# Pipelined attention, one-pass layernorm statistics and moved gate computation in an eight-core transformer block

## The edit

Stage 1: the mean, subtraction, square and sum become two `bn_stats` on half rows and one `bn_aggr`; the normalisation subtracts and scales in one instruction straight from x, so the x buffer is released there. The gate leaves stage 1: only the router's logits are kept, and `emit_gates(h)` computes the gate of tile h after head h of the first query chunk, on VectorE and ScalarE. Stage 3: pL has four buffers instead of two, and pO shares the first two; the context matmul of a tile is issued three tiles behind its logits matmul (`DEPTH`). The reciprocal and cast of the sums on VectorE become Ln and Exp(-x) on ScalarE.

```diff
-                EMIT("v", lambda e, slot=slot: e.reduce_sum(
-                    st1[:, 0:1], x_sb[:, slot * D:(slot + 1) * D], axis=AX.X, negate=True))
-                DR("v")
-                EMIT("v", lambda e: e.tensor_scalar_mul(st1[:, 0:1], st1[:, 0:1], 1.0 / D))
-                DR("v")
-                vxc = EMIT("v", lambda e, slot=slot: e.tensor_scalar_add(
-                    xc[:, :], x_sb[:, slot * D:(slot + 1) * D], st1[:, 0:1]), "tV")
-                x_slot_free[slot] = ("tV", vxc)
-                DR("v")
-                EMIT("v", lambda e: e.tensor_mul(sq[:, :], xc[:, :], xc[:, :]))
-                DR("v")
-                vvar = EMIT("v", lambda e: e.reduce_sum(st1[:, 1:2], sq[:, :], axis=AX.X), "tV")
+                EMIT("v", lambda e, slot=slot: e.bn_stats(
+                    bs_t[:, 0:6], x_sb[:, slot * D: slot * D + 512]))
+                EMIT("v", lambda e, slot=slot: e.bn_stats(
+                    bs_t[:, 6:12], x_sb[:, slot * D + 512:(slot + 1) * D]))
+                DR("v")
+                vvar = EMIT("v", lambda e: e.bn_aggr(ba_t[:, :], bs_t[:, :]), "tV")
                 W("s", "tV", vvar)
-                EMIT("s", lambda e: e.activation(st1[:, 2:3], st1[:, 1:2], AF.Ln,
-                                                 bias=eps_t[:, 0:1], scale=1.0 / D))
+                EMIT("s", lambda e: e.activation(st1[:, 2:3], ba_t[:, 1:2], AF.Ln,
+                                                 bias=eps_t[:, 0:1], scale=1.0))
                 DR("s")
                 vrstd = EMIT("s", lambda e: e.activation(st1[:, 3:4], st1[:, 2:3], AF.Exp,
                                                          scale=-0.5), "tS")
                 W("v", "tS", vrstd)
                 if last_tr is not None:
                     W("v", "tT", last_tr)
-                vxn = EMIT("v", lambda e: e.tensor_scalar_mul(xnb[:, :], xc[:, :], st1[:, 3:4]), "tV")
+                DR("v")
+                vxn = EMIT("v", lambda e, slot=slot: e.tensor_scalar(
+                    xnb[:, :], x_sb[:, slot * D:(slot + 1) * D],
+                    ba_t[:, 0:1], st1[:, 3:4], op0=ALU.subtract, op1=ALU.mult), "tV")
+                x_slot_free[slot] = ("tV", vxn)
...
-                vpb2 = EMIT("v", lambda e, lg=lg: e.tensor_add(lg, pb2[:, 0:E], br_t[:, :]), "tV")
+                vpb2 = EMIT("v", lambda e, j=j: e.tensor_add(
+                    lg_all[:, j * E:(j + 1) * E], pb2[:, 0:E], br_t[:, :]), "tV")
                 bank_done("v", "pb2", "tV", vpb2)
...
-            pL = [a2.enter_context(nc.psum_tensor("pL0", [128, 512], F32)),
-                  a2.enter_context(nc.psum_tensor("pL1", [128, 512], F32))]
+            pL = [a2.enter_context(nc.psum_tensor("pL%d" % i, [128, 512], F32))
+                  for i in range(4)]
             pC = [a2.enter_context(nc.psum_tensor("pC0", [65, 512], F32)),
                   a2.enter_context(nc.psum_tensor("pC1", [65, 512], F32))]
             pB = a2.enter_context(nc.psum_tensor("pB", [64, 512], F32))
-            pO = [a2.enter_context(nc.psum_tensor("pO0", [128, 512], F32)),
-                  a2.enter_context(nc.psum_tensor("pO1", [128, 512], F32))]
+            pO = [pL[0], pL[1]]
...
+            def emit_gates(j):
...
+                EMIT("v", lambda e, lg=lg: e.reduce_max(rs1[:, 0:1], lg, axis=AX.X, negate=True))
+                DR("v")
...
+                vnm2 = EMIT("v", lambda e, u=u: e.reduce_max(
+                    rs1[:, 1:2], u, axis=AX.X, negate=True), "tV")
+                W("s", "tV", vnm2)
+                DR("s")
+                vexp = EMIT("s", lambda e, lg=lg, eg=eg: e.activation(
+                    eg, lg, AF.Exp, bias=rs1[:, 0:1], scale=1.0), "tS")
+                W("v", "tS", vexp)
...
+                EMIT("v", lambda e, j=j, p_=p_: e.tensor_scalar_mul(
+                    gates[:, j * E:(j + 1) * E], p_, rs1[:, 3:4]), "tV")
...
+            DEPTH = 3
...
-                        lb = lctr % 2
...
-                        W("t", gate[0], gate[1])
...
+                    for i in range(nt_ + DEPTH):
+                        if i < nt_:
+                            t = i
+                            qv0 = max(0, 128 * t - 512 * qc)
+                            lb = lctr % 4
+                            lctr += 1
+                            lbn = "pL%d" % lb
+                            bank_wait("t", lbn)
+                            vlg = EMIT("t", lambda e, t=t, qc=qc, hp=hp, hb=hb, qv0=qv0, lb=lb:
...
+                            vex = EMIT("s", lambda e, t=t, qv0=qv0, lb=lb: e.activation(
+                                pT[:, 512 * t + qv0: 512 * (t + 1)],
+                                pL[lb][:, qv0:512], AF.Exp, scale=0.125), "tS")
...
+                        if i >= DEPTH:
+                            t = i - DEPTH
+                            qv0 = max(0, 128 * t - 512 * qc)
+                            gv = gate_vals[t]
+                            W("t", gv[0], gv[1])
+                            if t == 0:
+                                bank_wait("t", cpn)
+                            vpv = EMIT("t", lambda e, t=t, h=h, hp=hp, qv0=qv0,
+                                       first=(t == 0), last=(t == nt_ - 1):
+                                       e.matmul(pC[hp][:, qv0:512],
+                                                v_sb[:, t * NH * 65 + 65 * h: t * NH * 65 + 65 * h + 65],
+                                                pT[:, 512 * t + qv0: 512 * (t + 1)],
+                                                start=first, stop=last), "tT")
+                            pv_reads[t] = vpv
...
-                    bank_wait("v", cpn)
-                    DR("v")
-                    EMIT("v", lambda e, hp=hp: e.reciprocal(rrow_f[:, :], pC[hp][64:65, :]))
-                    DR("v")
-                    vrb = EMIT("v", lambda e: e.tensor_copy(rrow_b[:, :], rrow_f[:, :]), "tV")
-                    W("t", "tV", vrb)
+                    bank_wait("s", cpn)
+                    DR("s")
+                    EMIT("s", lambda e, hp=hp: e.activation(rrow_f[:, :], pC[hp][64:65, :], AF.Ln))
+                    DR("s")
+                    vrb = EMIT("s", lambda e: e.activation(rrow_b[:, :], rrow_f[:, :], AF.Exp,
+                                                           scale=-1.0), "tS")
+                    bank_done("s", cpn, "tS", vrb)
+                    W("t", "tS", vrb)
...
+                    if qc == 0:
+                        emit_gates(h)
```

More of the change, by code:

```diff
@@ L95, in build_nc @@
         eps_t = ctx.enter_context(nc.sbuf_tensor("eps_t", [128, 1], F32))
+        lg_all = ctx.enter_context(nc.sbuf_tensor("lg_all", [128, NT * E], F32))
+        rt8 = ctx.enter_context(nc.sbuf_tensor("rt8", [128, 6 * E], F32))
+        rs1 = ctx.enter_context(nc.sbuf_tensor("rs1", [128, 8], F32))
         wr_sb = ctx.enter_context(nc.sbuf_tensor("wr_sb", [128, ND * E], BF16))
@@ L121, in build_nc @@
             x_sb = a1.enter_context(nc.sbuf_tensor("x_sb", [128, 2 * D], F32))
-            xc = a1.enter_context(nc.sbuf_tensor("xc", [128, D], F32))
             xnb = a1.enter_context(nc.sbuf_tensor("xnb", [128, D], BF16))
-            sq = a1.enter_context(nc.sbuf_tensor("sq", [128, D], F32))
+            bs_t = a1.enter_context(nc.sbuf_tensor("bs_t", [128, 12], F32))
+            ba_t = a1.enter_context(nc.sbuf_tensor("ba_t", [128, 2], F32))
             st1 = a1.enter_context(nc.sbuf_tensor("st1", [128, 8], F32))
-            rt8 = a1.enter_context(nc.sbuf_tensor("rt8", [128, 6 * E], F32))
-            rs1 = a1.enter_context(nc.sbuf_tensor("rs1", [128, 8], F32))
             w_sb = a1.enter_context(nc.sbuf_tensor("w_sb", [128, ND * D], BF16))
@@ L209, in build_nc @@
                 bank_wait("v", "pb2")
[L210 to L215, removed]
-                vpb2 = EMIT("v", lambda e, lg=lg: e.tensor_add(lg, pb2[:, 0:E], br_t[:, :]), "tV")
-                bank_done("v", "pb2", "tV", vpb2)
-                DR("v")
-                EMIT("v", lambda e, lg=lg: e.reduce_max(rs1[:, 0:1], lg, axis=AX.X, negate=True))
-                DR("v")
-                EMIT("v", lambda e, lg=lg, ind=ind: e.tensor_scalar(
-                    ind, lg, rs1[:, 0:1], 0.0, op0=ALU.add, op1=ALU.is_ge))
-                DR("v")
[L224 to L244, removed]
+                vpb2 = EMIT("v", lambda e, j=j: e.tensor_add(
+                    lg_all[:, j * E:(j + 1) * E], pb2[:, 0:E], br_t[:, :]), "tV")
+                bank_done("v", "pb2", "tV", vpb2)
                 DR("v")
@@ L362, in build_nc @@
             pv_reads = {}
+            gate_vals = {}
             wo_waited = False
+            def emit_gates(j):
+                lg = lg_all[:, j * E:(j + 1) * E]
+                eg = rt8[:, 1 * E:2 * E]
+                ind = rt8[:, 2 * E:3 * E]
+                ind2 = rt8[:, 3 * E:4 * E]
+                u = rt8[:, 4 * E:5 * E]
+                p_ = rt8[:, 5 * E:6 * E]
+                DR("v")
```

(79 more changed lines are left out.)

## The computation

```python
xn = layernorm(x)                                  # eps 1e-5
q, k, v = xn @ wq, xn @ wk, xn @ wv                # 16 heads of 64
logits = einsum('bqhd,bkhd->bhqk', q, k) / sqrt(64)  # causal mask
attn = einsum('bhqk,bkhd->bqhd', softmax(logits), v).reshape(B, S, 1024) @ wo
r = xn @ Wr + br                                   # router, 8 experts
gate = softmax(where(top2_mask(r), r, -inf))
h = relu(einsum('td,edh->teh', xn, W1) + b1)       # hidden 4096
y = einsum('teh,ehd->ted', h, W2) + b2
out = x + attn + einsum('ted,te->td', y, gate)
```

## The kernel as it stood

| | |
|---|---|
| median of 3 runs | 6476.63 us (6476.5 to 6479.64) |
| profiled execution: own time, span of its slowest core | 6476.61 us, 6475.0 us |
| busy over the span | PE 4654.7 us (72%), DVE 1700.5 (26%), ACT 708.1 (11%) |
| exponential of the logits (L388), ACT | 640 instructions, 341.2 us |
| reciprocal of the sums (L414), DVE | 64 instructions, 214.5 us |
| q projection starts, first exponential in the chain of waits | 215.33 us, 437.51 us |
| output projection of the last chunk ends | about 2185 us |
| granted TensorE clock, 600 to 2080 us; 2400 to 4000 us | 0.50 to 0.54; 1.00 |
| PE busy, the same two stretches | 678 of 1480 us; 1414 of 1600 us |
| PE busy and clock, 2160 to 2180 us (output projection) | 12.0 of 20 us; 0.67 |
| activation table loads up to 2100 us | 1 |

### One profiled run, no edit

The page is one execution under the profiler, slowest core; times in us unless marked ns, Lnnn a source line. Parts: engine busy times, 40 slices in busy tenths (PEclk is TensorE's granted clock), DMA queues, the critical chain, the costliest instruction groups (busy, mean ns, idle before and its releaser), DMA issues.

```text
span 6475.0 us, 53916 instructions; the slowest of 8 cores (6462.2 to 6475.0 us)
## 1 busy us (share of the span) xinstructions
PE 4654.7 (72%) x19528; PEld 1875.3 (29%) x19528; DVE 1700.5 (26%) x2571; ACT 708.1 (11%) x1249; POOL 94.6 (1%) x116
## 2 busy tenths in 40 slices
PE   0563444445444488888988889889988888888883
PEld 0220101001111133333433333333433333333331
DVE  6324222221111122222222222222222222222222
ACT  0111111221222000000000000000000000000000
POOL 0000000000000000000000000000000000000000
PEclk9975555555555699999999999999999999999996
DMA  2120000000000312122212221222122212221203
GB/s 60 20 52 0 0 0 0 0 0 0 0 0 0 68 30 33 30 36 33 33 27 39 33 33 26 40 33 33 27 40 33 33 28 39 33 33 27 40 14 104
DMA packets 113593, 179.93 MB, mean 28 GB/s; under 512 B 4160, under 2 KB 70080, under 8 KB 113088
## 3 DMA queue, kind: packets, MB, share of 16 engines
q0 software_dynamic: 105616, 142.72, 13.7%
q1 hardware_dynamic: 7728, 33.75, 1.6%
HBM read 306.58 MB, written 12.58 MB: 49 GB/s over the span
## 4 chain that ended last, share of the span: by engine, by line
PE 72%; DVE 11%; issue 8%; ACT 5%; DMA 2%; DVEq 1%; ACTq 0%; SPq 0%; POOL 0%; POOLq 0%
PE pH L576 28%; PE pY L622 28%; PE pC L406 5%; ACT pT L388 5%; PE pL L378 5%; DVE rrow_f L414 3%; DVE hT L599 3%; PE pb L260 2%; PE pO L445 1%; PE pY L630 1%; DMA x_sb<-x 1%; DVEq L69 1%; DVE pT L395 1%; PE pb L299 1%; PE pB L419 1%
## 5 line engine op out<-in xcount | busy, mean ns | idle before, releaser
L576 PE MATMUL pH<-xnT,w1r 128*128 128x512 bf16 x8192 | 1823.7, 381 | 435.8 <-DVE hT L599 393.1
L622 PE MATMUL pY<-w2q,hT 128*128 128x512 bf16 x8192 | 1794.1, 379 | 57.0 <-DVE hT L599 57.0
L576 PEld LDWEIGHTS pH<-xnT,w1r 128*128 128x128 bf16 x8192 | 787.6, 98 | 1465.7 <-issue 563.6
L622 PEld LDWEIGHTS pY<-w2q,hT 128*128 128x128 bf16 x8192 | 789.5, 98 | 1053.6 <-issue 122.8
L648 DVE SCALAR_TENSOR_TENSOR acc<-pY,gates,acc 128x512 f32<-128x512 f32 x1024 | 721.7, 746 | 1192.1 <-PE pY L622 819.0
L599 DVE TENSOR_SCALAR hT<-pH,b1sb 128x512 bf16<-128x512 f32 x512 | 360.8, 746 | 1893.6 <-PE pH L576 1893.6
L406 PE MATMUL pC<-pT,v_sb 128*65 128x512 bf16 (+3 forms) x640 | 347.0, 542 | 630.0 <-ACT pT L388 350.1
L593 ACT ACTIVATE hT<-pH,b1sb 128x512 bf16<-128x512 f32 x512 | 324.1, 684 | 3855.3 <-PE pH L576 3855.3
L388 ACT ACTIVATE pT<-pL 128x512 bf16<-128x512 f32 (+3 forms) x640 | 341.2, 533 | 1375.8 <-PE pL L378 1375.8
L378 PE MATMUL pL<-qT,kT 64*128 64x512 bf16 (+3 forms) x640 | 345.2, 539 | 13.5 <-SPq L330 13.5
L395 DVE TENSOR_TENSOR pT<-pT,tril_b 128x128 bf16<-128x128 bf16 x256 | 57.7, 225 | 1108.3 <-ACT pT L388 1105.6
(11 more groups left out here) (60 smaller groups left out, 584.7 us busy)
## 6 DMA issues: line engine op xcount, KB each, us to landing
w2q<-w POOLq DMA_DIRECT2D x32, 2048.0 KB, 14.4
w1r<-w POOLq DMA_DIRECT2D x64, 1024.0 KB, 8.9
x_sb<-x SPq DMA_DIRECT2D x32, 512.0 KB, 4.1
out<-acc SPq DMA_DIRECT2D x16, 512.0 KB, 2.9
xnts<-xnT SPq DMA_DIRECT2D x1, 4096.0 KB, 12.3
xnT<-xnts SPq DMA_DIRECT2D x1, 4096.0 KB, 16.7
w_sb<-wq POOLq DMA_DIRECT2D x1, 2048.0 KB, 24.8
w_sb<-wk POOLq DMA_DIRECT2D x1, 2048.0 KB, 16.8
```

What stands on the lines that cost most here:

```text
L576: ins = e.matmul(pH[sc][:, :], w1r[:, s_ * ND * 512 + d * 512 + fo: s_ * ND * 512 + d * 512 + fo + 128], xnT2[:, d * S + 512 * sc: d * S + ...
L622: ins = e.matmul(pY[pp + dh][:, :], hT[:, ft * S + 128 * j: ft * S + 128 * (j + 1)], w2q[:, ws * 8 * D + ft * D + 512 * dh: ws * 8 * D + f ...
```

## Forecast, written ahead of the run

The prediction took TensorE's two matmuls per tile at the half clock, or ScalarE at the full clock, to bound attention's tiles; 6,477 less 860 for attention and 96 for stage 1 gave about 5,520 us, range 5380 to 5670.

## Measured

Change in run time: -13.8%.

The changed kernel takes 5578.2 to 5587.6 us, 5582.6 us in the profiled execution, whose span is 5581.0 us. The ratio to the kernel before is 0.8619, with a 95% interval of 0.8606 to 0.8631: 895 us less. (In some executions of either kernel one die runs at a lower clock, and the median of all ten of the changed kernel is 5888.52 us; all times compared here are from executions without that.)

The account below looks back on a forecast made before the run.

Parts of the forecast that it names:

- the overlap inside attention: Attention: with three tiles in flight the dearer engine bounds a full tile, 1.08 us (TensorE, clock 0.50) or 0.60 (ScalarE), not 2.04.
- the ends of the heads: Attention, between heads: TensorE's 4.25 us wait becomes Ln and Exp, an estimated 1.6 us, plus about 0.8 us of draining tiles.
- Table reloads between Ln and Exp: Attention, ScalarE: if every switch reloaded an activation table, some 200 us would come back, about 5,720 us; no separate chance given.
- stage 1: Stage 1: the gate's 2.9 us leave each tile and statistics fall from 5.74 to 2.7 us, 96 us over 16 tiles.
- the gate is not saved: Attention, first query chunk: the moved gate was charged about 3 us per head, within the 9.0 us at half clock.
- the way to end slower: Experts: their 4,200 us lose clock 1.00; with a quarter at half clock about 6,570 us; slower overall got 0.01.
- a mixture: Attention: TensorE denser but still idle at each head's end, so between half and full clock, a gain near 860 us.
- The step from "denser" to "the clock rises": Attention: TensorE, denser than before, was expected to get the full clock part of the time, lifting the gain near 860 us.
- half-clock case: Attention at clock 0.50: TensorE's two matmuls bound a tile at 1.08 us; 973 us instead of some 1,748, a gain of 775.
- full-clock case: Attention at full clock: ScalarE bounds a tile at 0.60 us; 757 us in all, a gain of 991.

## Looking back

### Why the prediction was right in its parts and wrong on the clock

**The result.** The change takes 895 us off 6477 us, to 5583 us; forecast were 956 us, a time of 5520 us. The main cause is the overlap inside attention. With the lookahead of three tiles alone taken out again the kernel took 6270 us: 688 of the 895 us. A full tile costs 2.04 us as a chain of logits matmul, exponential and context matmul, and 1.11 us when TensorE goes on with other tiles while ScalarE works. A head of the last query chunk took 34.4 us without the lookahead and 17.9 with it: twelve full tiles give 11.2 us of the difference, the four tiles on the diagonal, whose chain has VectorE's mask in it too, and the head's end give the rest.

**Right: the ends of the heads.** TensorE waited 4.25 us at each head's end for a 3.35 us reciprocal and a cast; Ln and Exp on ScalarE make it 1.67 us (forecast 1.6). With the inversion alone put back on VectorE the kernel took 5746.9 us, 164 us more; 64 x 2.58 us is 165. Table reloads between Ln and Exp, priced at some 200 us as a risk, did not come: the profile lists one activation table load, in the first stage, as before.

**Right: stage 1.** Forecast were 96 us; the projections start 94.7 us earlier. About half is the statistics (5.74 to 2.46 us in front of the normalisation), half the gate.

**Right: the gate is not saved.** The forecast charged about 3 us for it to each head of the first chunk. There VectorE has the masks behind the gate, and TensorE waits up to 4.19 us for them. With the gate alone back in stage 1 the kernel took the same time, 5583 us: stage 1 gets 46 us longer, the first chunk 46 us shorter. The gate lies on the path that TensorE waits for in either place.

**The sum closes.** Lookahead 688, inversion 164, less 46 for the gate: 806 us in attention, where the traces show 803. The experts kept their clock (1.00 from 2000 to 4000 us), so the loss there that the forecast named as the way to end slower did not come.

**Wrong: the clock.** The forecast had two cases, 775 us for attention at the half clock and 991 at the full one, and took a mixture, 860 us, because TensorE would be denser. TensorE did become denser, 91% busy in the last chunk instead of 47%, and the clock stayed at 0.50; 803 us were gained. The step from "denser" to "the clock rises" failed. With the half-clock case alone the forecast would have been 5606 us, 23 us from the measured time instead of 63; that 5520 us is still near comes from the two cases lying only 216 us apart, not from the mixture. Attention is now bound by TensorE's two matmuls per tile, 0.53 to 0.57 us each at the 1.2 GHz level; ScalarE idles 0.51 us in each tile.

Why the clock stayed is settled in part. With the logits matmul contracting over all 128 partitions instead of 64, and no other instruction changed, the clock in the three longer chunks was 0.80 and the kernel took 5406 us, 176 us less; with 128 output rows in the context matmul as well it took 5405 us. So the idle 1.67 us at the heads' ends, present in all of these runs, are not what held the clock at 0.50, and the logits matmul on half of the partitions has to do with it. Three things changed with it, though, and no run takes them apart: the part of the array in use; the spacing, since at the same 0.50 a logits and a context matmul start 0.53 to 0.57 us apart with 64 partitions and 0.43 with 128; and the numbers that are multiplied, because the logits are then the sum of two heads' and the attention result is another one. The closer spacing also shortens a tile from 1.11 to 0.85 us at the half clock, so part of the 176 us is not the clock's: for a head of the last chunk, 17.98 us and then 11.93, it makes at most 4.0 of the 6.05 us by an estimate from these tiles. The forecast's price of 0.54 us for a matmul at the half clock, read from start to start off the trace, holds about 0.11 us of this alternation without naming it, and so its half-clock case came out near the measured time.

A sign stood in the profile before: the output projection, 60% busy with 2 us of idle time behind every group, got 0.67. There the two heads' matmuls on the lower and the upper 64 partitions follow each other in turn, while attention issues them one head at a time. One line of that timeline:

```profile
2162.53 3.43 PE L445 MATMUL pO<-wo_sb,ctx_all 64*128 64x512 bf16 x16 [1.99 <-DVE acc L462]
```

Sixteen such matmuls took 3.43 us, 0.21 us each, where one of attention's takes 0.53 to 0.57: the two halves worked at the same time. Whether attention's logits matmuls would gain from such pairs was not tested.

The Trainium skill's page "TensorE: Matmul & The Clock Gate" says in "What's actually happening" that the clock is set by how busy TensorE has been recently. Read as busy share in the profile, these traces do not bear it out: 226.0 of 249.5 us busy came with 0.50, and 149.0 of 191.0 us with 0.85. The measurement decides.

**Mis-sized, smaller.** At the half clock the forecast was 28 us too cautious: heads of the four chunks take 17.9, 13.5, 9.07 and 8.7 us where 18.2, 13.9, 9.7 and 9.0 were put, about 26 us over 16 heads each. And the full-clock case bounded a tile by ScalarE at 0.60 us; in the run with 128 partitions three exponentials in a row span 1.57 us, so they start 0.49 us apart, and 0.60 us was the time of one exponential and not their spacing.

### What to carry to other kernels

When three engines hand a tile round in a circle, issue the consumer some tiles behind the producer first; the gain per tile is read from the timeline as the chain's length less the busiest engine's own spacing. Price the busiest engine at the clock it has now, and give a higher clock a chance of its own, not half of the sum: ask in which stretch of the same trace matmuls of the same shape, in the same order, were granted it. Compare the spacing of alternating matmuls with that of equal ones in a row: here 0.53 to 0.57 us against 0.42 at the same clock, a cost that no wait in the profile shows. A dependent chain of small operations that is moved beside other work costs the same again if the engine it goes to releases the critical one.

### What the runs showed of the hardware

- The granted clock did not follow the busy share: 0.50 at 91% busy with logits matmuls on 64 partitions, 0.85 at 78% busy with 128 partitions, otherwise the same instructions. What in this moved the clock stays open.
- At the 1.2 GHz level, matmuls of 512 columns started 0.53 to 0.57 us apart where those over 64 and over 128 partitions alternated, each weight load at its own matmul's start; with 128 partitions in both they started 0.43 us apart, each weight load beside the matmul before.
- In the output projection, 16 matmuls of 64 partitions and 512 columns, on the lower and the upper half in turn, took 3.43 us, 0.21 us each.
- ScalarE overlaps consecutive exponentials: each is listed at 0.60 us, but three span 1.57 us, where one after the other would need 1.80.
- Inverting a row of 512 sums took 3.35 us as a reciprocal on VectorE, and 0.59 and 0.63 us as Ln and Exp on ScalarE, without a table load between them.
